# Weights issued from a second DMA queue and a different first table: the start of a small vision tower

### What does this kernel compute?

```python
h = silu(patches @ W1 + b1) @ W2 + b2                 # 768 -> 256 -> 256
# gated linear attention on layernorm(h)
Bu_proj = (xn @ B_w.T) @ C_w.T                        # 256 -> 64 -> 256
decay = sigmoid(log_decay)                            # one factor per channel
h += sigmoid(xn @ gate_w.T + gate_b) * exclusive_scan(decay, Bu_proj)   # over 16 tokens
# mixture of 4 experts, top 2, on layernorm(h)
rh = gelu(xn @ rW1 + rb1); probs = softmax(rh @ rW2 + rb2)
h += sum over the top 2 of  prob_e * (gelu(xn @ We1[e] + be1[e]) @ We2[e] + be2[e])
```

### What was edited?

The six transfers of W1 go from SyncE's queue to ScalarE's, ahead of the small vector of biases. W2 of the embedding moves behind the three attention matrices in SyncE's queue. ScalarE begins with a dummy Silu on the zero tile and, instead of a sigmoid at the start, computes a tanh of half the argument behind the six steps; VectorE makes 0.5 + 0.5 tanh of it. The dummy Silu behind the steps goes. VectorE rounds the rows of step 0. The zero matmuls ahead of step 0 are 7 instead of 10.

```diff
@@ sync
             for k in range(KC):
                 sp.dma_start(x_raw[:, k, half(0)], xT[k, :, half(0)]).then_inc(x_in[k], 16)
-                sp.dma_start(w1_raw[:, k, :], w1[k * P:(k + 1) * P, :]).then_inc(x_in[k], 16)
-            sp.dma_start(w2_raw[:, :, :], w2.rearrange("(c p) n -> p c n", p=P)).then_inc(w2_in, 16)
             sp.dma_start(bw_raw[0:S, :], bw[:, :]).then_inc(attn_in, 16)
             sp.dma_start(cw_raw[0:S, :], cw[:, :]).then_inc(attn_in, 16)
             sp.dma_start(gw_raw[:, :, :], gw.rearrange("(c p) n -> p c n", p=P)).then_inc(attn_in, 16)
+            sp.dma_start(w2_raw[:, :, :], w2.rearrange("(c p) n -> p c n", p=P)).then_inc(w2_in, 16)
@@ scalar
+            for k in range(KC):
+                act.dma_start(w1_raw[:, k, :], w1[k * P:(k + 1) * P, :]).then_inc(x_in[k], 16)
             act.dma_start(vec[:, :], vecs[:, :]).then_inc(vec_in, 16)
...
                 act.wait_ge(x_in[n], 32 if hf == 0 else 16)
+                if n == 0:
+                    hi_part(w1_hi[:, k, :], w1_raw[:, k, :], x_hi_ok)
+                    return
                 if hf == 0:
                     nc.scalar.activation(w1_hi[:, k, :], w1_raw[:, k, :], ACT.Copy)
...
-            act.wait_ge(vec_in, 16)
-            nc.scalar.activation(decay[:, :], vec[:, V_LD:V_LD + DC], ACT.Sigmoid).then_inc(decay_ok, 1)
+            act.wait_ge(zero_ok, 1)
+            nc.scalar.activation(unused[:, 0:1], zero[:, 0:1], ACT.Silu)
             for k in range(KC):
                 x_high(0, k)
-            table(0, ACT.Silu)
+            act.wait_ge(vec_in, 16)
+            nc.scalar.activation(decay[:, :], vec[:, V_LD:V_LD + DC], ACT.Tanh, scale=0.5).then_inc(decay_ok, 1)
             x_high(1, 0)
@@ vector
+            dve.wait_ge(x_in[0], 32)
+            V.tensor_copy(x_hi[:, 0, half(0)], x_raw[:, 0, half(0)]).then_inc(x_first_ok, 1)
+            dve.wait_ge(x_first_ok, 1)
             for k in range(KC):
                 x_low(0, k)
...
             dve.wait_ge(decay_ok, 1)
+            then(V.tensor_scalar(decay[:, :], decay[:, :], 0.5, 0.5, ALU.mult, ALU.add))
             dve.wait_ge(ones_ok, 1)
@@ tensor
                 pe.wait_ge(x_hi_ok, hf * KC + k + 1)
+                if hf == 0 and k == 0:
+                    pe.wait_ge(x_first_ok, 1)
...
             pe.wait_ge(zero_ok, 1)
-            keep_warm(10)
+            keep_warm(7)
```

More of the change, by code:

```diff
@@ L186, in tower @@
     w2e_in = [sem(f"w2e_in{e}") for e in range(E)]
-    x_hi_ok, x_ok = sem("x_hi_ok"), sem("x_ok")
+    x_first_ok, x_hi_ok, x_ok = sem("x_first_ok"), sem("x_hi_ok"), sem("x_ok")
     rw1_hi_ok, ones_ok, bw_ok, columns_done = sem("rw1_hi_ok"), sem("ones_ok"), sem("bw_ok"), sem("columns_done")
```

### Where does the old version spend its time?

The page is one execution under the profiler, slowest core; times in us unless marked ns, Lnnn a source line. Parts: engine busy times, 40 slices in busy tenths (PEclk is TensorE's granted clock), DMA queues, the critical chain, the costliest instruction groups (busy, mean ns, idle before and its releaser), DMA issues.

```text
span 221.8 us, 4399 instructions
## 1 busy us (share of the span) xinstructions
PE 207.5 (94%) x1220; PEld 173.4 (78%) x1221; DVE 128.6 (58%) x311; ACT 110.2 (50%) x199; POOL 91.7 (41%) x94
## 2 busy tenths in 40 slices
PE   7899999999999998999999999999999999999900
PEld 2578746864778987988999999999999999999900
DVE  1683968688848477887554555555455555455300
ACT  4684545996786264404453345453344543354500
POOL 0000499999970530315644224443324442112340
PEclk9999999999967999999999999999999999999995
DMA  5999960799889210010431223221233211222222
GB/s 173 332 347 385 416 242 0 242 350 366 307 216 238 46 36 28 0 27 24 65 62 24 41 47 47 47 24 25 45 47 47 47 21 27 24 24 25 27 24 24
DMA packets 16939, 25.18 MB, mean 113 GB/s; under 512 B 1600, under 2 KB 13120, under 8 KB 16800
## 3 DMA queue, kind: packets, MB, share of 16 engines
q1 hardware_dynamic: 12080, 18.99, 24.7%
q0 software_dynamic: 4704, 6.03, 17.5%
q10 hardware_dynamic: 144, 0.01, 0.0%
HBM read 20.31 MB, written 4.72 MB: 113 GB/s over the span
## 4 chain that ended last, share of the span: by engine, by line
PE 81%; DMA 5%; DVE 4%; ACT 4%; issue 2%; POOL 1%; SPq 1%; DVEq 0%; POOLq 0%
PE bank L997 15%; PE bank L999 14%; PE bank L998 14%; PE bank L1242 6%; PE bank L1094 6%; DMA out_rows<-y_w,scatter_idx 3%; PE bank L1109 3%; PE bank L1024 2%; PE bank L1128 2%; PE bank L1025 2%; PE bank L1019 2%; DMA w_raw<-in_w 2%; PE bank L1129 2%; PE bank L1214 2%; PE bank L1132 2%; PE bank L1059 2%
## 5 line engine op out<-in xcount | busy, mean ns | idle before, releaser
L371 POOL DMA_INDIRECT out_rows<-y_w,scatter_idx x19 | 30.3, 1594 | 65.6 <-ACT y_w L537 57.2
L997 PE MATMUL bank<-w2e_hi,hT_hi 128*128 x152 | 44.5, 293 | 0.0
L999 PE MATMUL bank<-w2e_hi,hT_lo 128*128 x152 | 43.0, 283 | 0.0
L998 PE MATMUL bank<-w2e_lo,hT_hi 128*128 x152 | 43.0, 283 | 0.0
L925 DVE TENSOR_TENSOR hpre<-bank,be_bc 128x512 f32<-128x512 f32 x38 | 26.1, 691 | 27.1 <-PE bank L999 25.7
L582 DVE TENSOR_TENSOR hT_lo<-hT_raw,hT_hi 128x512 fp32r<-128x512 f32 x38 | 26.1, 691 | 16.4 <-ACT hT_hi L530 16.4
L997 PE MATMUL bank<-w1e_hi,xg_hi 128*128 x76 | 30.4, 400 | 0.8 <-DVE xg_lo L582 0.8
L998 PE MATMUL bank<-w1e_lo,xg_hi 128*128 x76 | 29.8, 392 | 0.0
L999 PE MATMUL bank<-w1e_hi,xg_lo 128*128 x76 | 29.7, 391 | 0.0
L343 POOL DMA_INDIRECT xg<-xn_rows,gather_idx x19 | 19.7, 1036 | 23.4 <-DVE scatter_idx L810 8.1
L997 PEld LDWEIGHTS bank<-w2e_hi,hT_hi 128*128 128x128 f32 x152 | 29.1, 191 | 0.1
(11 more groups left out here) (188 smaller groups left out, 344.7 us busy)
## 6 DMA issues: line engine op xcount, KB each, us to landing
w1e_raw<-in_we SPq DMA_DIRECT2D x4, 1024.0 KB, 11.3
w2e_raw<-in_we SPq DMA_DIRECT2D x4, 1024.0 KB, 9.8
x_raw<-in_xT SPq DMA_DIRECT2D x12, 256.0 KB, 4.9
be_bc<-in_be SPq DMA_DIRECT2D x1, 2048.0 KB, 8.2
out_rows<-h SPq DMA_DIRECT2D x2, 512.0 KB, 6.6
xn_rows<-xn SPq DMA_DIRECT2D x2, 512.0 KB, 7.4
w2e_lo<-in_we POOLq DMA_DIRECT2D x2, 512.0 KB, 8.6
w_raw<-in_w SPq DMA_DIRECT2D x6, 128.0 KB, 4.9
```

The source lines that it names most:

```text
L371: nc.gpsimd.indirect_dma_start(out=out[:, :], out_offset=bass.IndirectOffsetOnAxis(ap=scatter_idx[:, j:j + 1], axis=0), in_=y_w[:, j % 2, ...
L997: T.matmul(dst, st_hi, mv_hi, start=first, stop=False)
L998: T.matmul(dst, st_hi, mv_lo, start=False, stop=False)
L999: return T.matmul(dst, st_lo, mv_hi, start=False, stop=last)
```

### What were the times without the change?

| | |
|---|---|
| median of 3 runs | 223.33 us (223.31 to 224.1) |
| profiled execution, its own time | 223.63 us |
| its span in the profile | 221.8 us |
| TensorE busy | 207.5 us, 94% |
| VectorE busy | 128.6 us, 58% |
| ScalarE busy | 110.2 us, 50% |
| GpSimd busy | 91.7 us, 41% |
| chain that ended last | TensorE 81%, DMA 5%, VectorE 4%, ScalarE 4% |

### Did it help?

Run time went up by 0.78%.

| | before | changed |
|---|---|---|
| median of 8 executions | 223.34 us | 225.37 us |
| lowest to highest | 222.87 to 224.79 us | 224.45 to 226.32 us |
| span of the profiled execution | 221.8 us | 223.7 us |
| ratio to before | | 1.0078, 95% interval 1.0056 to 1.0099 |

The changed kernel is slower by 0.8%; the medians lie 2.0 us apart. A second set of executions, taken with the last experiments, gave 225.7 us against 223.73 us, a ratio of 1.0104 (1.0066 to 1.0142). Ratios leave out an execution over 1.5% above the fastest of its kernel, which here is one, of 226.81 us, of the kernel with the early table load.

What follows compares the result with a forecast made beforehand. TensorE sets the pace after about 10 us; second part at 6.95 us plus 34 x 0.234 = 8.0 us ends the half at 14.9 against 15.16 us, 0.2 us gained: 223.1 us, range 221.7 to 224.8 us.

Steps and rivals of the forecast that it cites:

- the rest of the kernel: Everything behind the first embedding half: moves with the half's end, 0.2 us early, to 223.1 us.
- The late start: Kernel start: seven ScalarE issues put the table load at about 3.8 us, first matmul at about 5.8 us, 0.8 us later.
- The lag: Step 0 of the embedding: second part starts 1.14 us after the first, as before, at 6.95 us.
- the pace: First embedding half: 34 remaining matmuls at 0.234 us take 8.0 us and end at 14.9 us against 15.16 us.
- the strongest way to the other side: First ten or so embedding matmuls run slow, 0.15 to 0.2 us more each: about 225.0 us; slower by over 0.5%: 0.23.
- The starvation of the first steps: Embedding steps, 6 to 10 us: TensorE's waiting for data is gained, the late start lost, 0.2 us remains.
- the second table load: Between the roundings: it no longer stands there, but TensorE did not wait for it.
- the arrival of the attention matrices: Attention matrices: they arrive earlier than TensorE asks for them.

Runs made afterwards that it cites:

- the last experiments: Changed kernel run again unaltered: 225.7 us; kernel before with three idle ScalarE copies ahead of the first rounding and 13 zero matmuls instead of 10: 223.85 us.

### Why was the prediction wrong?

The prediction had three steps. ScalarE's seven issues would push its table load back, so that the first real matmul would start 0.8 us late; the 34 matmuls behind its first two would then follow each other at 0.234 us and end the half at 14.9 us, 0.2 us early; the rest of the kernel would move with that, to 223.1 us, at most 224.8 us. Measured were 225.37 us.

**The late start was right and slightly too small.** An issue takes 0.48 us from one to the next, not 0.44 us, and the table load started at 4.24 us instead of 3.8 us. The first real matmul came at 6.09 us instead of 5.8 us, and at 6.53 us in a second trace. The lag of 1.13 us to the second part held.

**The step that failed is the pace: 34 matmuls at 0.234 us.** They took 9.44 us, 0.278 us each, and the half ended at 16.66 us instead of 14.9 us. TensorE had gone idle for 1.8 us behind the seven zero matmuls, and from 7.56 to 10.97 us the granted clock was 0.50, the lower level: eight matmuls started 0.42 to 0.43 us apart instead of 0.234 us, which is 1.5 us. This is the main cause of the outcome: the half ends 1.50 us later, and the span is 1.9 us longer. In the second trace the half ended at 16.72 us, 1.1 us of it by the slow pace and the rest by a start at 6.53 us. The slow pace was named as the strongest way to the other side and priced at 225.0 us, which is close, but slower was given a chance of only 0.23, while the slow pace stands in both traces of the changed kernel, and the range ended below the measured time. The rows held the warning: the ten zero matmuls took 0.38 us each on average, so TensorE was slow for most of them, and three of them were taken away while the gap behind them grew.

What the runs show of this cause, link by link:

- With the six issues of W1 back on SyncE and all the rest of the change kept, the kernel took 223.38 us, 0.9987 of before (0.997 to 1.0004). The part that costs is the issuing on ScalarE and what comes of it.
- With the table load put ahead of five of the six issues, on the same queue, it took about 224.2 us, 1.0016 of before (0.9992 to 1.004). Within that part most of it is the table load behind the issues.
- In the kernel before, with the first matmul held back to 5.92 us and TensorE kept busy meanwhile, it took 223.85 us, 1.0012 of before (0.9991 to 1.0034), and the half ended at 14.90 us. The late start does no harm by itself, only by the idle TensorE.
- With eleven zeros instead of seven in the changed kernel the pace was fast, the half ended at 15.71 us and the kernel took 224.68 us: filling the gap alone brought back 0.95 us in the trace and 0.7 us in the median.
- With seven zeros instead of ten in the kernel before, the half ended at 15.61 us and the kernel took 224.13 us. Few zeros hurt little where the data come right behind them.

**The starvation of the first steps was not removed.** The prediction took it that data would no longer hold up the 34 matmuls. Issuing from two queues did not make them land sooner: the last of W1 reached its rounding at 10.95 us in one trace of the changed kernel and 12.02 us in the other, against 11.32 us before, while the busy share of the DMA engines reads 0.90 or more in every microsecond from 4 to 20 us in both. The Trainium skill says as much ("DMA: Bandwidth & Descriptors", "Issuing engines are not separate DMA queues"): transfers from several engines end up on the same 16 DMA engines, and only issue time is saved. The traces agree. Here the saved issue time of SyncE was paid by ScalarE, the engine that the first matmul waited for.

**Off the path, as predicted,** were the second table load and the arrival of the attention matrices: without the one and with the other early, but W1 back on SyncE, the kernel took 223.38 us, and nothing that can be measured is gained.

**What stays open:** with eleven zeros the changed kernel is still 1.0 us above before (1.0004 to 1.0072). In its trace step 1's data reached ScalarE at 7.18 us, in the two traces of the changed kernel by 6.05 and 6.38 us; whether two queues make this arrival worse as a rule, or it was this execution, was not told apart. The kernel with the early table load, whose pace was fast in its trace, took 224.2 us, 0.8 us more than with W1 back on SyncE. The two intervals overlap slightly, so a smaller cost of the two queues, or a slow pace in some of its executions, is neither shown nor ruled out.

### What carries over to other kernels?

What stands behind an issue in an engine's program waits for it: six issues at 0.48 us put a table load of 1.28 us, and all behind it, 3 us later. With the load in front of five of them, it ran from 1.16 us, the five went out from 1.23 us on, while it ran and behind it, and the last of them ended only 0.1 us later. Issue from the engine whose first result is needed last, or put the table load in front. When the first real matmul moves, the filling ahead of it has to move with it, up to the moment the data arrive; here a start 0.9 us late with TensorE busy cost nothing measurable, and one 1.05 us late with TensorE idle ended the half 1.5 us late.

### What did the runs show of the hardware that was not expected?

The column of the granted clock can read 1.00 while TensorE runs at half pace. In the second trace of the changed kernel it is 1.00 from 4 to 12 us, and the matmuls of 512 columns start 0.43 us apart until about 10 us. In the kernel before with seven zeros it is the same until 9.6 us, and the zero matmuls at the very start are 0.43 us apart under a 1.00 in every trace. The records of the traces show why. The clock record of a trace begins with the first rise: at 4.27 us in the kernel before, at 4.15 and 10.32 us in the two traces of the changed kernel, at 9.77 us in the kernel before with seven zeros. Ahead of that entry it holds nothing, the column reads 1.00, and the distances between starts go from 0.43 us to 0.23 us or less just there. That distance is the surer measure of the pace at the beginning of a kernel.

The same program ended its first half equally late by two different courses of the clock, falling at 7.56 us in one execution and not rising before 10.3 us in another. With seven zeros the fast pace came at 4.99 us in one execution (the table load early) and at 9.77 us in another (the kernel before), although the zeros ran alike from 1.18 to 4.3 us in both. With zeros up to the first real matmul it came at 4.27 us (ten), 4.73 us (thirteen) and 6.31 us (eleven).

Issues of transfers can go out beside a table load: with the load first, it ran from 1.16 to 2.44 us on ScalarE, and three issues from the same engine's queue went out from 1.23 to 2.59 us.
